# Gate weights transposed by DMA through a DRAM scratch tensor, in place of TensorE transposes and VectorE copies

**Trace summary.** How to read it: one execution, slowest core, us unless ns; L and a number is a source line. 1 busy time by engine, 2 the same in 40 slices (tenths; PEclk the granted TensorE clock), 3 DMA queues, 4 the chain that set the end, 5 groups by cost and what they waited for, 6 DMA issues and landing times.

```text
span 3892.8 us, 64413 instructions; the slowest of 8 cores (3885.5 to 3892.8 us)
## 1 busy us (share of the span) xinstructions
PE 3593.5 (92%) x18939; PEld 1807.3 (46%) x19282; DVE 2244.2 (58%) x3564; ACT 1376.4 (35%) x2379; POOL 294.2 (8%) x276
## 2 busy tenths in 40 slices
PE   3555699999999999999999999999994999999999
PEld 2444445554444444445544444444442444444444
DVE  4555336767767777777778888888771112222111
ACT  3444334444555555565553344444440000000000
POOL 0000010111110111100000000000000111111110
PEclk8777799999999999999999999999998999999999
DMA  5444332222222222322223333333227555555554
GB/s 197 152 152 152 121 105 83 84 84 81 81 77 79 80 72 71 90 67 82 75 86 100 103 94 99 87 88 95 85 69 223 183 172 170 172 170 171 171 172 128
DMA packets 261104, 449.57 MB, mean 115 GB/s; under 512 B 91936, under 2 KB 174112, under 8 KB 256544
## 3 DMA queue, kind: packets, MB, share of 16 engines
q1 hardware_dynamic: 260768, 445.42, 38.0%
HBM read 361.45 MB, written 83.89 MB: 114 GB/s over the span
## 4 chain that ended last, share of the span: by engine, by line
PE 85%; SPq 1%; issue 1%; DMA 1%; DVE 0%; POOL 0%; DVEq 0%; POOLq 0%
PE dnb L627 67%; PE avb L658 6%; PE scb L641 6%; PE scb L644 2%; PE dtb L673 1%; SPq L593 1%; PE scb L648 1%; PE smb L665 1%; PE smb L666 1%; DMA gth<-gst 0%; DMA rx<-xqt 0%; DMA ath<-ust 0%; DMA wstg<-wq 0%; SPq L544 0%; DVE rcp L719 0%
## 5 line engine op out<-in xcount | busy, mean ns | idle before, releaser
L627 PE MATMUL dnb<-act,wpan 128*128 128x512 bf16 x11994 | 3033.7, 380 | 70.9 <-DVE rt L749 34.5
L627 PEld LDWEIGHTS dnb<-act,wpan 128*128 128x128 bf16 x12288 | 1185.0, 98 | 1377.6 <-issue 68.3
L705 DVE TENSOR_TENSOR acc<-acc,pp 128x512 f32<-128x512 f32 (+3 forms) x1289 | 794.2, 616 | 463.5 <-ACT pp L787 336.2
L787 ACT ACTIVATE pp<-scb,bsl 128x512 bf16<-128x512 f32 (+3 forms) x1129 | 665.7, 590 | 701.6 <-PE scb L648 238.5
L811 POOL CAST wpan<-wstg 128x1024 bf16<-128x1024 f32 x256 | 283.8, 1115 | 3444.8 <-PE dnb L627 2518.5
L749 DVE SCALAR_TENSOR_TENSOR rt<-dnb,rg 128x512 f32<-128x512 f32 x128 | 88.6, 692 | 738.6 <-PE dnb L627 674.9
L641 PE MATMUL scb<-qu,kt 128*128 128x512 bf16 (+3 forms) x1397 | 475.1, 340 | 1.7
L658 PE MATMUL avb<-pp,vt 128*128 128x512 bf16 (+3 forms) x1395 | 474.3, 340 | 1.8
L719 DVE RECIPROCAL rcp<-smb 128x512 f32<-128x512 f32 x128 | 429.1, 3352 | 15.9 <-PE smb L666 14.9
L782 ACT ACTIVATE pp<-scb 128x512 bf16<-128x512 f32 x288 | 171.8, 596 | 515.2 <-PE scb L644 474.6
L373 PE MATMUL trb<-c_ident,xn 128*128 128x128 bf16 x1024 | 94.5, 265 | 218.9 <-DVE xt L393 86.0
(11 more groups left out here) (43 smaller groups left out, 1420.4 us busy)
## 6 DMA issues: line engine op xcount, KB each, us to landing
wstg<-wq SPq DMA_DIRECT2D x128, 512.0 KB, 4.5
qws<-qw SPq DMA_DIRECT2D x128, 512.0 KB, 4.0
wstg<-wo SPq DMA_DIRECT2D x128, 512.0 KB, 5.9
xb<-xq SPq DMA_DIRECT2D x16, 2048.0 KB, 8.9
xb<-xr SPq DMA_DIRECT2D x16, 2048.0 KB, 9.1
rx<-xqt SPq DMA_DIRECT2D x128, 256.0 KB, 3.6
out<-ro SPq DMA_DIRECT2D x128, 256.0 KB, 3.8
qth<-qst SPq DMA_DIRECT2D x128, 128.0 KB, 2.0
```

The source lines that it names most:

```text
L627: m = e.matmul(dnb[d % 2][:], wpan[p % 2][:, 128 * j:128 * (j + 1)], act_cols(c, j), start=(j == 0), stop=(j == 31))
L705: e.tensor_tensor(out=acc[u % 2][:, lo:hi], in0=acc[u % 2][:, lo:hi], in1=pp[k % 4][:, lo:hi], op=ALU.add).then_inc(s_ac, 1)
L787: e.activation(pp[k % 4][:, lo:hi], scb[k % 2][:, lo:hi], AF.Exp, bias=bsl[u["h"] % 2][:, b:b + 1]).then_inc(s_ex, 1)
```

**Old kernel.**

- median time: 3901.34 us (3895.88 to 4491.57, 3 runs)
- profiled execution, its own time: 3894.29 us
- span of its slowest core: 3892.8 us
- busy TensorE / VectorE / ScalarE / GpSimd: 3593.5 / 2244.2 / 1376.4 / 294.2 us
- chain that ended last: TensorE 85% of the span, L627 alone 67%, the transposes L673 1%
- first to last transpose L673: 1679.4 to 2909.0 us, 1024 of them, 219 ns each by the record
- copies L730: 128, 684 ns each (median)

**Computes.**

```python
xn = layernorm(x)                                  # x: (4, 4096, 4096) f32
q  = (xn @ Wq) -> 32 heads of 128; k, v = xn @ Wkv # one K/V head shared by all
s  = softmax(q k^T * 128**-0.5 + alibi, causal) v @ Wo
w  = (qweight * scales + scaled_zeros).reshape(4096, 4096)   # groups of 128 inputs
g  = silu(xn @ w.T + bias)
out = x + s * g
```

**Modification.** The eight transposes, the PSUM tile and the copy of each quarter are gone. The dequantized quarter (128x1024 bf16) is stored to a DRAM scratch tensor as eight blocks of 128 rows of 256 bytes, and a transposing transfer reads the 1024x128 block back into `wpan`. Both are issued by SyncE. The two buffers of dequantized weights come free when the store has landed, no longer when the transposes have read them. Places: load of `wpan` at 3 + 26 * quarter of the panel before the one it is for, store 30 places before it, dequantization 26 before the store, weight load 50 before that.

```diff
--- before.py
+++ after.py
@@ -154,12 +154,13 @@
         for start, first in ((0, 0), (O0, 128)):
             put(PANEL * (start + p - 1) + 3 + 26 * qd, "wcast", first + k)
             put(PANEL * (start + p - 1) + 3 + 26 * qd - 50, "wload", first + k)
-        at = PANEL * (F0 + p - 1) + 9 + 30 * qd
-        put(at, "dtr", k)
-        put(at - 44, "deq", k)
-        put(at - 100, "fload", k)
+        at = PANEL * (F0 + p - 1) + 3 + 26 * qd
+        put(at, "dld", k)
+        put(at - 30, "dst", k)
+        put(at - 56, "deq", k)
+        put(at - 106, "fload", k)
         if qd == 0:
-            put(at - 101, "sload", p)
+            put(at - 106, "sload", p)
     for k in range(128):
         put(32 * k + 31, "qev", k)
         put(32 * k + 37, "qst", k)
@@ -237,6 +238,7 @@
     qth = nc.dram_tensor("qth", [H, QR], BF16, kind="Internal").ap()
     ath = nc.dram_tensor("ath", [H, QR], BF16, kind="Internal").ap()
     gth = nc.dram_tensor("gth", [H, QR], BF16, kind="Internal").ap()
+    wth = nc.dram_tensor("wth", [32 * H, 128], BF16, kind="Internal").ap()
 
     st0 = ExitStack()
 
@@ -264,7 +266,7 @@
     s_wc = sem("s_wc")
     s_fl, s_sl = sems("s_fl", 2), sems("s_sl", 2)
     s_dqv, s_dqs = sem("s_dqv"), sem("s_dqs")
-    s_dt, s_de = sem("s_dt"), sem("s_de")
+    s_ds, s_dl = sems("s_ds", 2), sems("s_dl", 8)
     s_mm = sem("s_mm")
     s_qe, s_qst = sem("s_qe"), sems("s_qst", 2)
     s_th, s_t1, s_gt, s_gst = sem("s_th"), sem("s_t1"), sem("s_gt"), sems("s_gst", 2)
@@ -504,7 +506,6 @@
     scb = [ps(st0, f"scb{i}", 512, F32) for i in range(2)]
     avb = [ps(st0, f"avb{i}", 512, F32) for i in range(2)]
     smb = ps(st0, "smb", 512, F32)
-    dtb = ps(st0, "dtb", 1024, BF16)
 
     def unit_rows(u, dram):
 
@@ -543,6 +544,18 @@
                     w = wq[_head_at(p)] if k < 128 else wo[p]
                     e.dma_start(out=wstg[k % 2][:], in_=w[:, 1024 * qd:1024 * (qd + 1)]
                                 ).then_inc(s_wl[k % 2], 16)
+                for k in turn("dst", at):
+                    e.wait_ge(s_dqv, k + 1)
+                    e.wait_ge(s_dqs, k + 1)
+                    e.dma_start(out=wth[1024 * k:1024 * (k + 1), :].rearrange("(g p) i -> p g i", p=128),
+                        in_=wdq[k % 2][:].rearrange("p (g i) -> p g i", i=128)
+                        ).then_inc(s_ds[k % 2], 16)
+                for k in turn("dld", at):
+                    p, qd = divmod(k, 4)
+                    e.wait_ge(s_ds[k % 2], 16 * (k // 2 + 1))
+                    e.wait_ge(s_mm, 4 * (F0 + p - 1))
+                    e.dma_start_transpose(wpan[p % 2][:, 1024 * qd:1024 * (qd + 1)], wth[1024 * k:1024 * (k + 1), :]
+                                          ).then_inc(s_dl[4 * (p % 2) + qd], 16)
                 for k in turn("tload", at):
                     if k >= 2:
                         e.wait_ge(s_sc, UNITS[64 + 16 * (k - 1)]["n0"])
@@ -612,7 +625,8 @@
                         if p < F0:
                             e.wait_ge(s_wc, 4 * p + j // 8 + 1)
                         elif p < O0:
-                            e.wait_ge(s_de, 4 * (p - F0) + j // 8 + 1)
+                            f = p - F0
+                            e.wait_ge(s_dl[4 * (f % 2) + j // 8], 16 * (f // 2 + 1))
                         else:
                             e.wait_ge(s_wc, 128 + 4 * (p - O0) + j // 8 + 1)
                     if p == O0 and j % 8 == 0:
@@ -664,15 +678,6 @@
                         e.wait_ge(s_rec, k)
                     e.matmul(smb[:], c_ones[:], s_h[:], start=True, stop=False)
                     e.matmul(smb[:], c_ones[:], s_l[:], start=False, stop=True).then_inc(s_den, 1)
-                for k in turn("dtr", at):
-                    e.wait_ge(s_dqv, k + 1)
-                    e.wait_ge(s_dqs, k + 1)
-                    if k >= 1:
-                        e.wait_ge(s_de, k)
-                    for g in range(8):
-                        m = e.transpose(dtb[:, 128 * g:128 * (g + 1)],
-                                        wdq[k % 2][:, 128 * g:128 * (g + 1)], c_ident[:])
-                    m.then_inc(s_dt, 1)
 
         @block.vector
         def _(e):
@@ -682,7 +687,7 @@
                     e.wait_ge(s_fl[k % 2], 16 * (k // 2 + 1))
                     e.wait_ge(s_sl[p % 2], 16 * (p // 2 + 1))
                     if k >= 2:
-                        e.wait_ge(s_dt, k - 1)
+                        e.wait_ge(s_ds[k % 2], 16 * (k // 2))
                     for g in range(1, 8, 2):
                         gg = 8 * qd + g
                         m = e.tensor_scalar(out=wdq[k % 2][:, 128 * g:128 * (g + 1)],
@@ -723,12 +728,6 @@
                         e.wait_ge(s_ust[k % 2], 16 * (k // 2))
                     e.tensor_tensor(out=ust[k % 2][:], in0=avb[k % 2][:], in1=rcp[:], op=ALU.mult
                                     ).then_inc(s_nr, 1)
-                for k in turn("dtr", at):
-                    p, qd = divmod(k, 4)
-                    e.wait_ge(s_dt, k + 1)
-                    e.wait_ge(s_mm, 4 * (F0 + p - 1))
-                    e.tensor_copy(out=wpan[p % 2][:, 1024 * qd:1024 * (qd + 1)], in_=dtb[:]
-                                  ).then_inc(s_de, 1)
                 for k in turn("tanh", at):
                     p, c = divmod(k, 4)
                     e.wait_ge(s_th, k + 1)
```

**After the run.** The edit saved 1.5% of the run time.

| | before | after |
|---|---|---|
| median time of the executions compared | 3898.6 us | 3840.4 us |
| ratio | | 0.9851, 95% interval 0.9822 to 0.9879 |
| profiled execution, its own time | 3894.29 us | 3840.16 us |
| span of its slowest core | 3892.8 us | 3838.6 us |
| busy TensorE | 3593.5 us | 3560.6 us |

The kernel became 58 us faster by the ratio (3898.6 x 0.0149) and 54 us by the two profiled executions.

What follows compares the result with a forecast made beforehand. The prediction took TensorE to bound the gate stage: 58 us of transposes removed, less some 7 us for edge waits and slower transfers, gave 3901 - 51 = 3850 us, range 3825 to 4180.

Steps and rivals of the forecast that it cites:

- TensorE sets the pace there: Gate stage, 1679.4 to 2910 us: TensorE busy 1223.75 of 1230.6 us, so work taken from it shortens the stage one for one.
- The transposes cost 0.45 us per quarter, 58 us: Gate stage: eight transposes hold TensorE 0.45 us per quarter until the next dense matmul, 58 us over 128 quarters.
- The copies are worth nothing: Gate stage, VectorE: removing the 128 copies of 684 ns gains nothing by itself, as VectorE has room.
- Seven microseconds taken off for waits at the edges and slower transfers: Edges of the gate stage: some 7 us of the 58 us gain lost to waits and slower transfers.
- the starting value: Whole kernel before the change: 3901 us, from which the forecast gain of 51 us was subtracted.
- The DMA engines would be just filled, the margin thin: Gate-stage DMA: 2048 more packets per quarter at 56 ns take up to 7.2 us of all 16 engines, just filling them.
- A transposing load of 12 us, one after another, 4150 us: Gate: serial 12 us loads make each quarter 2.4 us late, 307 us in all; slower by over 2% had chance 0.35.
- Which wait comes first when the queues do fill: Gate stage: with transposing loads late, the waits would stand before the dense matmuls; 2.4 us per quarter.

**Why the prediction was right where it was, and where it was wrong.**

The main cause of the outcome is TensorE time. In the gate stage TensorE is never short of work, and the 1024 transposes held it for 0.44 us per quarter of a panel, 56 us over 128 quarters. Two runs show it from both sides. With the transposes put back into the changed kernel, everything else of the change left in, it took 3896.88 us, 1.0006 (0.9995 to 1.0017) of the kernel before. With the transposes of the kernel before done twice, it took 3951.4 us, 1.0146 (1.0121 to 1.0170), 57 us more.

**TensorE sets the pace there.** Right. After the change it was busy all of 780.00 us of a 780.00 us window, at the full granted clock as before, and the gate stage (from 1218.5 to 1164.0 us) became 54.5 us shorter while all the other stages kept their length within 1 us.

**The transposes cost 0.45 us per quarter, 58 us.** Right, and the step that carried the forecast. The prediction had two readings of the rows: 0.45 us from the start of the next matmuls, and 0.60 us from the spacing of the weight loads. Only the first is a price. The matmul record of one transpose says 219 ns, but they overlap, and eight take 0.44 us. The Trainium skill (VectorE: DVE Perf Modes, The three transpose paths) gives 390 ns for a 128x128 bf16 transpose on TensorE. Here, with one following another, the runs show 55 ns each (0.44 us / 8), and the measurement decides.

**The copies are worth nothing.** Right. With 120 of the 684 ns copies on VectorE put back and no transposes, VectorE was busy 71 us longer and the kernel took 3838.63 us, against 3840.4.

**Seven microseconds taken off for waits at the edges and slower transfers.** Wrong, and the term of the sum that failed. No row stood behind it, and the runs show next to nothing in its place. With the transposes put back, everything that the change adds cost 0.0006 of the time, 2.3 us, at most 6.6 by the interval. The step from the gate to the output projection took 65.8 us before and 66.2 after, and the only wait for a new transfer is 4.7 us on ScalarE, which TensorE doesn't feel. Of the 9.6 us between the forecast 3850 and the measured 3840.4 us, 7 are this term and 2.4 the starting value (3901 for 3898.6). That the rest fits so closely is in part luck: by the two profiled executions (3894.3 and 3840.2 us) the starting value was 7 us too high and the price of 58 us some 4 us too high for the 54 measured, and these two partly cancel.

**The DMA engines would be just filled, the margin thin.** Wrong. With the next step, it is what made the chance of slower too high, 0.35, and the range too wide on the slow side, up to 4180 us. The prediction priced the 2048 new packets of a quarter at the mean packet of the trace, 56 ns. That mean has the 4 KB packets of the weight loads in it; the new packets have 256 bytes. From 1700 to 2600 us the share rose from 31.3 to 70.5% and the packets from 80400 to 290321: (0.705 - 0.313) x 16 x 900 us / 209921 = 27 ns each, half of the price (an estimate, as a few of these packets belong to other transfers). The stage ended at 0.65 to 0.72 of the engines, and it bore still more: with 120 of the 128 transposing loads issued twice (share up to 0.99) the kernel took 3841.62 us in one execution.

**A transposing load of 12 us, one after another, 4150 us.** It did not happen. A load of 256 KB lands 5.7 us after its issue began, where a plain store of 256 KB takes 5.4. By its place it is issued at least 71 places ahead of need, priced at some 21 us. In the trace SyncE was at times late: the shortest lead was 14.2 us, and every load had landed at least 7.1 us before the first matmul that reads it. The Trainium skill (Advanced Engine Details and Errata, X-Bar Transpose (TRN2)) says that transposing transfers are as fast as ordinary ones on this chip. The landing times of this case, 5.7 and 5.4 us, agree.

**Which wait comes first when the queues do fill.** Wrong. The prediction named the dense matmuls waiting for their weights. It compared the landing times with the 71 places ahead of the dense matmuls, and left out the shorter lead: the store has only 26 places, some 7.4 us (26 x 1164.0 / 4096), until the dequantization that may overwrite its buffer, in half of the quarters. In the changed kernel that just holds, with the five waits of 4.7 us in all. With store and load both doubled, engines busy 0.99 of the time, the kernel took 3892.39 us in one execution, and no dense matmul waited. The dequantization waited for its buffer to be stored (112.7 us on ScalarE), the exponentials stood behind it in the same list, and TensorE waited for those. The buffer that a store empties was the tight end, not the panel that a load fills. And the stores were late mostly at their issue: the median from the end of the dequantization to the issue of the store rose from 3.0 to 6.6 us, as SyncE's issues took 890 of 1050 us. The median from a store's issue to its landing rose only from 5.4 to 6.4 us.

**What to carry to other kernels.**

Where one engine has no idle time in a stage, work moved off it is worth its own time and no more: price it by the distance between the starts of its neighbours, not by the recorded length of the instruction, and test it by doing that work twice. Price new DMA traffic by packets of its own size, and compare landing time with the shortest lead between issue and need, that of the buffers to be freed included. Add up the issue times on the engine that issues, since a late issue costs as much as a late landing. Then look for the in-order list behind each new buffer wait, since a critical engine can be stopped through the queue of another that has room on average: transposes put 4 places behind the dequantization that waits for them, in half of the quarters, cost some 20 us more (3916 to 3919 us against 3896.88) than the same transposes put at least 26 places ahead of it.

**What the runs showed of the hardware that was not expected.**

- A transposing load of 1024x128 bf16 (256 KB, 256-byte rows) landed in 5.7 us in the median, counted from the start of its issue, with the DMA engines 70% busy. A plain store of the same size took 0.3 us less.
- Its issue holds SyncE longer than a plain one: 3.2 us in the median (1.2 to 4.8), where a store took 0.39 us. In the changed kernel that cost nothing, since the loads are issued at least 14.2 us ahead of need. With everything doubled it made the stores late.

  From the changed kernel:

```profile
L550 SPq DMA_DIRECT2D wth<-wdq x128: 377/394/2816, 1664.6 to 2838.8; - x128
L557 SPq DMA_TRANSPOSE wpan<-wth x128: 1159/3235/4804, 1678.1 to 2847.0; - x128
```

- A busy share of 0.99 of the 16 DMA engines did not by itself mean that anything came late: with the transposing load doubled, 188 GB/s were moved at 0.99, TensorE stood still 3.6 us in 400, and the kernel took 3841.62 us. With the store doubled too, 200 GB/s at the same 0.99, it stood still 24 us in 400, but there SyncE's list was nearly full as well, so this does not show where the DMA engines themselves end.
